# Loading the odd weights and the row weights tap by tap, in nine transfers a batch

## The chip, the core and the metric

One NeuronCore of one Trainium2 chip. The metric is the device time of one execution in microseconds (us); several executions of the kernel are compared by their median.

## The reference

A whitening of 32 images of 16 channels and 56 x 56 pixels, and behind it a deformable 3 x 3 convolution with batch norm and residual. Cut to what matters here (`KK` is 9, the taps of the 3 x 3 window):

```python
om = conv_general_dilated(x, w_off, ...) + b_off          # 27 planes: 9 off_y, 9 off_x, 9 mask logits
off_y, off_x, mask = om[:, :KK], om[:, KK:2 * KK], sigmoid(om[:, 2 * KK:])
py = off_y + hs + ky                                      # where tap k of a pixel is read
px = off_x + ws + kx
sampled = v00*w00 + v01*w01 + v10*w10 + v11*w11           # bilinear, zero outside the image
sampled = sampled * mask
out = einsum('bckhw,ock->bohw', sampled, w) + b           # 16 x 9 values to 16 channels
out = (out - mu) * rsqrt(var + eps) * gamma + beta        # statistics over batch and pixels
return relu(out) + x
```

## The kernel before

All arrays are float32. The kernel runs in stages with a barrier between them: whitening (to about 300 us), the convolution that makes the offsets, the weights of every tap and pixel, written to DRAM (to about 620 us), **the sampling stage** (620 to 2016 us), a correction for far offsets, and the batch norm. The change touches the sampling stage alone.

**The sampling stage** works on the 16 pairs of images one after the other. A pair has 29 steps (`STEPS`), each of two views of 9 taps x 56 columns, an even one and an odd one. Bilinear reading is done by multiplication with tents: 1 - |distance|, zero from a distance of 1 on. A step runs as follows:

- ScalarE (`distance`, line 998) makes the distances of the columns from `place`, VectorE (`cap`, line 1075) turns them into the tents `tent_x`.
- TensorE (`sample`, line 937) multiplies pieces of the image (`stage`) with the tents, 24 matmuls into `ps_even_v` and `ps_odd_v`.
- TensorE spreads the row weights `rows` over the partitions, for the even view into `ps_even_y` (line 912) and for one image of the odd view into `ps_odd_y` (line 920). ScalarE copies `ps_odd_y` into the first third of `odd_y` (line 1007) and `ps_even_v` into `even_v` (line 1013).
- VectorE multiplies samples and weights into `G`: the odd view (`weight_odd`, line 1059), whose second image's weights were loaded into `odd_y` over all 128 partitions, and the even view (`weight_even`, line 1067).
- TensorE reduces `G` over taps and channels (`reduce`, line 956), ScalarE adds the bias (line 1020), and GpSimd stores the result (line 868).

**The loads** are issued by SyncE, one after the other in program order, and every one reads DRAM. They are made for batches of 7 steps (`GROUP`), four to a pair; the 29th step uses small copies. There are two buffers of each kind, so a batch is loaded while the batch before it is worked on, into the buffer that the batch before that has left:

| function | lines | what | transfers a batch | runs in one transfer |
|---|---|---|---|---|
| `load_place` | 784 to 789 | `place`: a column position, the same on 32 partitions | 12 | 32 of 4704 bytes |
| `load_rows` | 791 to 797 | `rows`: row weights, on 48 partitions | 3 | 48 of 4704 bytes |
| `load_wide` | 799 to 803 | the odd weights in `odd_y`, each of 16 rows repeated on 8 partitions | 3 | 128 of 4704 bytes |
| `load_stage` | 811 to 817 | a band of the next pair's image | 4 | 96 of 1024 or 1088 bytes |
| `load_last` | 805 to 809 | odd weights of the 29th step | 3 a pair | 128 of 224 bytes |

A run of 4704 bytes is three taps of 7 rows of 56 pixels (`PIECE`); one tap is 1568 bytes, and the taps lie one behind the other both in DRAM and in the tile.

In the steps of `body` (line 827) SyncE waits before each kind: before `load_place` until the distances of the batch that used the buffer are made (at the batch's sixth step), before `load_rows` until its rows are spread, before `load_wide` until its odd views are weighted (both at the next batch's first step), before `load_stage` until the band was sampled. Ahead of the first pair it issues both batches' loads and then the bands. On the other side TensorE waits for `rows`, ScalarE for `place` and VectorE for the odd weights at the first step of each batch; how many transfers each counts is set by `PER_PLACE`, `PER_ROWS` and `PER_WIDE` in line 752.

Of the kernel before, what the change touches and what calls it, by code (L numbers as in the profile page):

```python
# [19 lines left out]
B, C, H, W = 32, 16, 56, 56  # L20
O = 16
KK = 9
# [6 lines left out]
PAIRS = B // 2  # L29
# [4 lines left out]
WIN = 8  # L34
# [16 lines left out]
GROUP = 7  # L51
BATCH = KK * GROUP * W
# [3 lines left out]
Y_KINDS = 2 * WIN  # L56
# [12 lines left out]
def program(nc, dr):  # L69
# [3 lines left out]
    def dram(name, offset, dims):  # L73

        return bass.AP(tensor=dr[name].tensor, offset=offset, ap=dims)

    def sub(tile, part, parts, offset, dims):

        pitch = tile[:].ap[0][0]
        return bass.AP(tensor=tile[:].tensor, offset=part * pitch + offset, ap=[[pitch, parts]] + dims)  # L80
# [12 lines left out]
    with outer:  # L93
# [397 lines left out]
        with ExitStack() as st:  # L491
# [9 lines left out]
            parts = [sb(f"parts{i}", Y_KINDS * DCH, f32r) for i in range(2)]  # L501
# [184 lines left out]
        with ExitStack() as st:  # L686
# [3 lines left out]
            PIECE = BATCH // 3  # L690
# [9 lines left out]
            rows = [sb(f"rows{b}", BATCH, f32r) for b in range(2)] + [sb("last_rows", ROW, f32r)]  # L700
# [3 lines left out]
            odd_y, last_odd = sb("odd_y", 3 * BATCH), sb("last_odd", 2 * 3 * W)  # L704
# [10 lines left out]
            rows_loaded = [sem(f"rows_loaded{b}") for b in range(3)]  # L715
            place_loaded = [sem(f"place_loaded{b}") for b in range(3)]
            wide_loaded = [sem(f"wide_loaded{b}") for b in range(3)]
# [31 lines left out]

                return image * BATCH + lo // W * GROUP * W + p % GROUP * W, [[GROUP * W, (hi - lo) // W], [1, W]]  # L750

            PER_PLACE, PER_ROWS, PER_WIDE = 12, 3, 3

            def arrived(loaded, transfers, n, it):

# [27 lines left out]
            def _(sp):  # L783
# [6 lines left out]

                def load_rows(pair, n):
                    pitch = rows[n % 2][:].ap[0][0]
                    for ky in range(3):
                        to = bass.AP(tensor=rows[n % 2][:].tensor, offset=ky * PIECE, ap=[[2 * pitch, 3 * Y_KINDS], [1, PIECE]])
                        sp.dma_start(to.bitcast(fp32),
                                     dram("parts", (n * B + pair * 2) * 2 * Y_KINDS * BATCH + ky * PIECE,
                                          [[BATCH, 3 * Y_KINDS], [1, PIECE]])).then_inc(rows_loaded[n % 2], 16)

                def load_wide(pair, n):
                    for ky in range(3):  # L800
                        sp.dma_start(sub(odd_y, 0, 128, (1 + n % 2) * BATCH + ky * PIECE, [[1, PIECE]]),
                                     dram("full", (n * PAIRS + pair) * 2 * WIN * BATCH + ky * PIECE,
                                          [[BATCH, 2 * WIN], [0, C // 2], [1, PIECE]])).then_inc(wide_loaded[n % 2], 16)

                def load_last(pair):
                    for kx in range(3):
# [13 lines left out]
                for n in range(2):  # L820
                    load_place(0, n)
                    load_rows(0, n)
                    load_wide(0, n)
# [707 lines left out]
```

## Time and profile before

| | |
|---|---|
| three runs | 2194.02, 2206.3, 2216.64 us |
| median | 2206.3 us |
| the profiled execution | 2216.39 us, span of its instructions 2214.5 us |
| VectorE busy | 1555.3 us, 70% of the span |
| TensorE busy, matmuls | 1464.9 us, 66% |
| ScalarE busy | 1208.5 us, 55% |
| GpSimd busy | 395.1 us, 18% |
| moved by DMA | 464.84 MB, 210 GB/s over the span |

SyncE only issues transfers and is not counted as busy in the profile; how long it issues and waits is seen in the timeline and in the waits of its queue. The trace names a transfer by tile and source. A transfer is made of packets on the core's 16 DMA engines; the packets under 512 bytes beside the loads are mostly the 4-byte ones with which a transfer reports that it has landed. The queue of kind "instruction" brings the engines' own programs.

### The profile page before, as it was taken

To read this page: it belongs to the slowest core of one execution; us is meant where nothing else is said; L and a number is where in the kernel's file an instruction comes from. 1 tells how busy PE (TensorE), PEld (TensorE's weight loads), DVE (VectorE), ACT (ScalarE), POOL (GpSimd) and SP (SyncE) were. 2 spreads that over 40 slices of the span, in tenths; PEclk is the share of its full clock that TensorE was granted. 3 is DMA by queue.
4 is the path that set the end of the run, shared out by engine and by line. 5 is a ranking of instruction groups with operands and counts; after the bars stand their busy time and mean duration, and the time that the engine had idled before them with its cause. 6 is when DMAs were issued, how large, how long until landed. Compare 5 with 4: busy or idle time off the path is not lost. (4 is left out here: it accounts for less than half of the span.)

```text
span 2214.5 us, 59304 instructions
## 1 busy us (share of the span) xinstructions
PE 1464.9 (66%) x24174; PEld 972.5 (44%) x24175; DVE 1555.3 (70%) x1718; ACT 1208.5 (55%) x1755; POOL 395.1 (18%) x743
## 2 busy tenths in 40 slices
PE   4745994000008888898889898888888888884330
PEld 4633331000005655665566666555656555552110
DVE  5335001998308998998899898887999898885215
ACT  2211224654106777776677777676777776762002
POOL 2000003665011112111111112111212211111000
PEclk9678997555558999999999999999999999997565
DMA  3087786899986999998899998988999999961008
GB/s 122 15 188 196 205 244 166 279 344 316 311 191 170 230 246 227 232 248 222 208 240 235 232 253 218 226 222 210 247 244 229 231 241 227 225 171 26 4 1 357
DMA packets 223021, 464.84 MB, mean 210 GB/s; under 512 B 65212, under 2 KB 155155, under 8 KB 219173
## 3 DMA queue, kind: packets, MB, share of 16 engines
q1 hardware_dynamic: 197200, 425.65, 73.1%
q0 software_dynamic: 20528, 21.23, 3.7%
q10 hardware_dynamic: 5030, 14.25, 2.1%
q8 instruction: 192, 3.15, 0.6%
q14 instruction: 71, 0.58, 0.1%
HBM read 354.00 MB, written 106.91 MB: 208 GB/s over the span
## 5 line engine op out<-in xcount | busy, mean ns | idle before, releaser
L937 PE MATMUL ps_even_v<-tent_x,stage 32*128 32x171 f32 (+3 forms) x5568 | 562.3, 328 | 156.7 <-DVE G L1059 106.0
L1059 DVE TENSOR_TENSOR G<-odd_y,ps_odd_v 128x1008 f32<-128x1008 f32 (+1 forms) x448 | 533.9, 1192 | 173.4 <-PE ps_odd_v L937 165.7
L1013 ACT COPY even_v<-ps_even_v 128x1008 f32<-128x1008 f32 (+2 forms) x464 | 450.9, 972 | 371.1 <-PE ps_odd_v L937 371.1
L937 PEld LDWEIGHTS ps_even_v<-tent_x,stage 32*128 32x128 f32 x5568 | 450.5, 192 | 310.2 <-issue 280.1
L937 PE MATMUL ps_odd_v<-tent_x,stage 32*128 32x171 f32 (+3 forms) x5568 | 564.6, 330 | 13.8 <-issue 13.8
L1067 DVE TENSOR_TENSOR G<-even_v,ps_even_y 128x1008 f32<-128x1008 f32 (+2 forms) x464 | 539.0, 1162 | 3.2 <-PE ps_even_y L912 1.3
L956 PE MATMUL ps_r<-G,conv_w 128*32 128x224 f32 (+3 forms) x9264 | 495.8, 338 | 29.6 <-issue 28.9
L937 PEld LDWEIGHTS ps_odd_v<-tent_x,stage 32*128 32x128 f32 x5568 | 442.5, 192 | 21.5 <-issue 21.5
L920 PE MATMUL ps_odd_y<-rows,sel 32*128 32x504 f32 (+1 forms) x448 | 225.1, 503 | 276.2 <-DMA rows<-scratch_parts 274.6
L868 POOL DMA_DIRECT2D scratch_conv<-res x448 | 216.4, 490 | 1013.2 <-ACT res L1020 977.3
L956 PEld LDWEIGHTS ps_r<-G,conv_w 128*32 128x32 f32 x9264 | 268.3, 110 | 201.7 <-issue 150.6
L998 ACT ACTIVATE dist_x<-place,at 128x504 f32<-128x504 f32 (+1 forms) x448 | 324.1, 724 | 14.4 <-DMA place<-scratch_px 14.4
L1007 ACT COPY odd_y<-ps_odd_y 128x504 f32<-128x504 f32 (+1 forms) x448 | 259.3, 579 | 6.2 <-PE ps_odd_y L920 6.2
L912 PE MATMUL ps_even_y<-rows,sel 32*128 32x504 f32 (+1 forms) x896 | 234.8, 504 | 3.4 <-issue 3.4
L1075 DVE TENSOR_SCALAR tent_x<-dist_x 128x504 f32<-128x504 f32 (+1 forms) x464 | 194.3, 419 | 51.8 <-ACT dist_x L998 50.1
L920 PEld LDWEIGHTS ps_odd_y<-rows,sel 32*128 32x128 f32 x448 | 85.3, 190 | 280.3 <-issue 280.2
L457 PE MATMUL ps_o<-x,woff 128*32 128x392 f32 x1536 | 131.9, 501 | 23.5 <-DMA x<-scratch_xh 23.3
L665 DVE SCALAR_TENSOR_TENSOR px<-ox,column 128x392 f32<-128x392 f32 x18 | 9.3, 560 | 155.9 <-DMA ox<-scratch_om 155.9
L912 PEld LDWEIGHTS ps_even_y<-rows,sel 32*128 32x128 f32 x896 | 92.4, 191 | 32.0 <-DVE G L1067 1.5
L476 ACT ACTIVATE om<-ps_o,boff 128x392 f32<-128x392 f32 x64 | 37.6, 588 | 121.9 <-PE ps_o L457 121.9
L457 PEld LDWEIGHTS ps_o<-x,woff 128*32 128x32 f32 x1536 | 49.7, 110 | 105.5 <-issue 90.0
L656 DVE TENSOR_TENSOR parts<-tent_y,parts 128x6272 fp32r<-128x6272 f32 x9 | 60.2, 6688 | 20.5 <-ACT parts L641 20.5
(158 smaller groups left out, 1037.6 us busy)
## 6 DMA issues: line engine op xcount, KB each, us to landing
place<-scratch_px SPq DMA_DIRECT2D x768, 147.0 KB, 3.6
odd_y<-scratch_full SPq DMA_DIRECT2D x192, 588.0 KB, 9.5
rows<-scratch_parts SPq DMA_DIRECT2D x192, 220.5 KB, 4.8
x<-scratch_xh SPq DMA_DIRECT2D x48, 406.0 KB, 6.1
stage<-scratch_xt SPq DMA_DIRECT2D x192, 96.0 KB, 9.3
scratch_parts<-parts SPq DMA_DIRECT2D x6, 2688.0 KB, 13.6
scratch_om<-om ACTq DMA_DIRECT2D x64, 196.0 KB, 7.2
scratch_full<-tent_y SPq DMA_DIRECT2D x12, 784.0 KB, 9.2
```

The lines of the kernel that those rows point to most:

```text
L457: m = nc.tensor.matmul(ps_o[ch % 2][32 * j:32 * j + 32, 0:CH], woff[:, (2 * kx + i) * 32:(2 * kx + i + 1) * 32], sub(x3[b], 0, 128, (h * H ...
L868: pool.dma_start(dram("conv", (pair * 2 + i) * O * HW + (blk * BLOCK + h * UNIT_ROWS) * W, [[HW, O], [1, UPX]]), res[b][32 * j:32 * j + O, ...
L912: m = nc.tensor.matmul(ps_even_y[:, i * 512 + lo:i * 512 + hi], sel[64 * i:64 * i + 32, :], taps(rows, 64 * i, 32, p, lo, hi), start=True, ...
L920: nc.tensor.matmul(ps_odd_y[:, lo:hi], sel[32:64, :], taps(rows, 32, 32, p, lo, hi), start=True, stop=True).then_inc(odd_spread, 1)
L937: m = nc.tensor.matmul(sub(ps_v[g % 2], 0, 128, i * 512 + lo + first, dims), stage[32 * g:32 * g + 32, j * IMAGE + v * C:j * IMAGE + (v + ...
L956: m = nc.tensor.matmul(ps_r[32 * j:32 * j + 32, first * W:(first + count) * W], conv_w[:, k * 32:(k + 1) * 32], sub(G, 0, 128, slot(it, v ...
L998: nc.scalar.activation(sub(dist_x[(STEPS * it + p) % 2], 0, 128, lo, [[W, (hi - lo) // W], [1, W]]), taps(place, 0, 128, p, lo, hi), ACT.A ...
L1007: nc.scalar.copy(here, sub(ps_odd_y, 0, 128, lo, [[W, (hi - lo) // W], [1, W]])).then_inc(odd_kept, 1)
L1013: nc.scalar.copy(two(even_v[(STEPS * it + p) % 2], ROW, 2 * p), two(ps_v[0], 512, 2 * p)).then_inc(even_kept, 1)
L1059: nc.vector.tensor_tensor(sub(G, 0, 128, slot(it, v) + lo, [[ROW, 2]] + straight), weights, sub(ps_v[1], 0, 128, lo, [[512, 2]] + straight ...
L1067: nc.vector.tensor_tensor(two(G, ROW, v, slot(it, v)), two(even_v[(STEPS * it + p) % 2], ROW, v), two(ps_even_y, 512, v), ALU.mult).then_i ...
L1075: nc.vector.tensor_scalar(tent_x[(STEPS * it + p) % 2][:, lo:hi], dist_x[(STEPS * it + p) % 2][:, lo:hi], 1.0, 1.0, ALU.min, ALU.subtract) ...
```

## The change

`load_rows` and `load_wide` loop over nine taps instead of three groups of three, and each transfer moves runs of one tap, 1568 bytes. The two constants that say how many transfers to count become nine. What is moved, from where, to where, and all waits stay as they were.

```diff
-            PER_PLACE, PER_ROWS, PER_WIDE = 12, 3, 3
+            PER_PLACE, PER_ROWS, PER_WIDE = 12, KK, KK
...
                 def load_rows(pair, n):
                     pitch = rows[n % 2][:].ap[0][0]
-                    for ky in range(3):
-                        to = bass.AP(tensor=rows[n % 2][:].tensor, offset=ky * PIECE, ap=[[2 * pitch, 3 * Y_KINDS], [1, PIECE]])
+                    for tap in range(KK):
+                        to = bass.AP(tensor=rows[n % 2][:].tensor, offset=tap * GROUP * W,
+                                     ap=[[2 * pitch, 3 * Y_KINDS], [1, GROUP * W]])
                         sp.dma_start(to.bitcast(fp32),
-                                     dram("parts", (n * B + pair * 2) * 2 * Y_KINDS * BATCH + ky * PIECE,
-                                          [[BATCH, 3 * Y_KINDS], [1, PIECE]])).then_inc(rows_loaded[n % 2], 16)
+                                     dram("parts", (n * B + pair * 2) * 2 * Y_KINDS * BATCH + tap * GROUP * W,
+                                          [[BATCH, 3 * Y_KINDS], [1, GROUP * W]])).then_inc(rows_loaded[n % 2], 16)
 
                 def load_wide(pair, n):
-                    for ky in range(3):
-                        sp.dma_start(sub(odd_y, 0, 128, (1 + n % 2) * BATCH + ky * PIECE, [[1, PIECE]]),
-                                     dram("full", (n * PAIRS + pair) * 2 * WIN * BATCH + ky * PIECE,
-                                          [[BATCH, 2 * WIN], [0, C // 2], [1, PIECE]])).then_inc(wide_loaded[n % 2], 16)
+                    for tap in range(KK):
+                        sp.dma_start(sub(odd_y, 0, 128, (1 + n % 2) * BATCH + tap * GROUP * W, [[1, GROUP * W]]),
+                                     dram("full", ((n * PAIRS + pair) * 2 * WIN * KK + tap) * GROUP * W,
+                                          [[BATCH, 2 * WIN], [0, C // 2], [1, GROUP * W]])).then_inc(wide_loaded[n % 2], 16)
```

SyncE's program at the start of the stage, before: the loads of two batches and then the bands.

```order
167 L801 DMA odd_y<-scratch_full 128x1x1176 x3
168 L787 DMA place<-scratch_px 32x1176 x12
169 L795 DMA rows<-scratch_parts 48x1176 x3
170 L801 DMA odd_y<-scratch_full 128x1x1176 x3
171 L814 DMA stage<-scratch_xt 32x3x256 x12
```

The same place now (the lines are one further on, since the new text is a line longer):

```order
167 L802 DMA odd_y<-scratch_full 128x1x392 x9
168 L787 DMA place<-scratch_px 32x1176 x12
169 L796 DMA rows<-scratch_parts 48x392 x9
170 L802 DMA odd_y<-scratch_full 128x1x392 x9
171 L815 DMA stage<-scratch_xt 32x3x256 x12
```

Each 3 has become a 9 and each 1176 elements have become 392; 24 more transfers stand ahead of the first band.

SyncE's program for one batch within a pair, now, with what it waits for at each kind:

```order
182 L787 DMA place<-scratch_px 32x1176 [waits x_distant]
183 L787 DMA place<-scratch_px 32x1176 x11
184 L796 DMA rows<-scratch_parts 48x392 [waits even_spread]
185 L796 DMA rows<-scratch_parts 48x392 x8
186 L802 DMA odd_y<-scratch_full 128x1x392 [waits odd_weighted]
187 L802 DMA odd_y<-scratch_full 128x1x392 x8
188 L815 DMA stage<-scratch_xt 32x3x256 [waits sampled]
189 L815 DMA stage<-scratch_xt 32x3x256 x3
```

The order and the waits are those of before; 12 transfers are added between the first `rows` and the band. The programs of TensorE, VectorE, ScalarE and GpSimd have the same instructions in the same order.

## Rows read from the trace of the kernel before

**Rows 1.** The page's costliest groups, VectorE at the odd view.
```profile
L1059 DVE TENSOR_TENSOR G<-odd_y,ps_odd_v 128x1008 f32<-128x1008 f32 (+1 forms) x448 | 533.9, 1192 | 173.4 <-PE ps_odd_v L937 165.7
```
**Rows 2.** Timeline of VectorE: start, duration, engine, line, idle before.
```profile
1065.06 1.20 DVE L1059 TENSOR_TENSOR G<-odd_y,ps_odd_v 128x1008 f32<-128x1008 f32 x1
...
1067.69 1.20 DVE L1059 TENSOR_TENSOR G<-odd_y,ps_odd_v 128x1008 f32<-128x1008 f32 x1
...
1072.98 1.21 DVE L1059 TENSOR_TENSOR G<-odd_y,ps_odd_v 128x1008 f32<-128x1008 f32 x1 [2.64 <-PE ps_odd_v L937]
...
2013.74 0.85 DVE L1067 TENSOR_TENSOR G<-even_v,ps_even_y 128x672 f32<-128x672 f32 x1
```
**Rows 3.** The page's DMA queues: packets, MB, share of 16 engines.
```profile
q8 instruction: 192, 3.15, 0.6%
```
**Rows 4.** Timeline of TensorE: the stage's first matmul, and one in mid-sample.
```profile
661.00 0.46 PE L937 MATMUL ps_even_v<-tent_x,stage 32*128 32x57 f32 x1 [28.00 <-DMA stage<-scratch_xt]
...
1071.99 0.31 PE L937 MATMUL ps_even_v<-tent_x,stage 32*128 32x171 f32 x1 [1.97 <-issue]
```
**Rows 5.** DMA queues in the stretch from 1069 to 1070 us.
```profile
q8 instruction: 1, 0.02, 8.0%
```
**Rows 6.** Timeline of SyncE's queue: start, duration of all issues, line, count.
```profile
678.92 5.95 SPq L787 DMA_DIRECT2D place<-scratch_px  x12
...
1075.00 6.14 SPq L787 DMA_DIRECT2D place<-scratch_px  x12
1081.18 1.79 SPq L795 DMA_DIRECT2D rows<-scratch_parts  x3
1083.02 2.42 SPq L801 DMA_DIRECT2D odd_y<-scratch_full  x3
1085.48 2.00 SPq L814 DMA_DIRECT2D stage<-scratch_xt  x4
...
1945.85 5.43 SPq L787 DMA_DIRECT2D place<-scratch_px  x12
...
1965.23 6.58 SPq L787 DMA_DIRECT2D place<-scratch_px  x12
...
1973.95 1.88 SPq L801 DMA_DIRECT2D odd_y<-scratch_full  x3
```
**Rows 7.** Waits of SyncE's queue, 678 to 1976 us: total, times, longest.
```profile
SPq L787 <- ACT dist_x L998: 301.1, 46, 10.9
SPq L787 <- POOL turn L886: 152.6, 16, 19.1
SPq L814 <- PE ps_odd_v L937: 29.0, 25, 3.5
SPq L801 <- DVE G L1059: 8.1, 15, 1.3
SPq L795 <- PE ps_even_y L912: 7.4, 14, 1.4
```
**Rows 8.** Issues of lines 801 and 807: ns min/median/max, first and last start.
```profile
L801 SPq DMA_DIRECT2D odd_y<-scratch_full x192: 514/598/1603, 628.0 to 1975.2; - x192
...
L807 SPq DMA_DIRECT2D last_odd<-scratch_full x48: 519/598/2092, 656.5 to 1933.1; - x48
```
**Rows 9.** One issue of SyncE's at 1125.23 us, and the queues meanwhile.
```profile
1125.23 1.66 SPq L787 DMA_DIRECT2D place<-scratch_px  x1
...
q8 instruction: 1, 0.02, 4.7%
```
**Rows 10.** The page's DMA issues: KB each, us to landing.
```profile
rows<-scratch_parts SPq DMA_DIRECT2D x192, 220.5 KB, 4.8
```
**Rows 11.** Packets at 650 to 655 us (4704 bytes), 658 to 660 us (1024).
```profile
DMA packets 271, 1.12 MB, mean 225 GB/s; under 512 B 32, under 2 KB 32, under 8 KB 271
...
DMA packets 529, 0.47 MB, mean 235 GB/s; under 512 B 77, under 2 KB 527, under 8 KB 529
```
**Rows 12.** Stretch 1095 to 1100 us: PE, PEld, DVE, ACT, POOL busy, clock, DMA.
```profile
1095.00:1100.00 5.00, 3.12 (x38) 2.74 (x41) 2.43 (x3) 2.09 (x3) 0.78 (x3) 0.50 0.43 78
```

## The prediction

> **What bounds the kernel now.** I read the page first, then VectorE's and TensorE's timelines, then SyncE's queue, which the change alone touches. VectorE paces the sampling stage: where nothing disturbs it, one odd multiplication follows the last after 2.63 us [rows 2], so a pair of 29 steps would take 76.3 us and a batch, a quarter of a pair, 19.1 us. But there are 173.4 us of idle time ahead of line 1059 [rows 1]. Part of it is seen at 1072.98 us: the multiplication starts 2.64 us late, because TensorE stood still in the middle of a sample for 1.97 us with "issue" as the reason, no data missing [rows 2, 4]. One packet of the instruction queue was under way just before, between 1069 and 1070 us [rows 5]; that queue moved 3.15 MB in 192 packets, 16 KB each [rows 3]. I read this as TensorE waiting for its own program, whose packet has to pass through DMA engines that are full of odd weights. So the stage has two paces: VectorE's 19.1 us a batch, and what these stops make of it. From the first `place` group within the pairs at 678.92 us to the last at 1965.23 us there are 61 batches [rows 6], 21.09 us each.
>
> SyncE is not the bound now, but it is near. Its waits add up to 498.2 us [rows 7]; without the first of 19.1 us, which lies ahead of 678.92 us, that is 479.1 / 61 = 7.9 us a batch. It issues for 21.09 - 7.9 = 13.2 us of every batch.
>
> **What the change costs, part by part.**
>
> 1. *Issues added.* Six `rows` and six `odd_y` transfers a batch. Three `rows` take 1.79 us and three `odd_y` 1.88 us where nothing disturbs them [rows 6]; with the gap behind each, 0.63 and 0.64 us from one to the next. Does a shorter run make an issue cheaper? `last_odd` has the form of an odd-weight transfer, 128 partitions, with runs of 224 bytes, and its median is the same 598 ns [rows 8]. So the price stays, and 12 issues cost 6 x 0.63 + 6 x 0.64 = 7.6 us bare.
>
> 2. *What holds an issue up.* Some issues take far longer: one `place` issue 1.66 us, while a packet of the instruction queue was on its way [rows 9]; three `odd_y` took 2.42 us instead of 1.88 [rows 6]. From the least disturbed ones, gaps of 0.04 us with them, a batch would be 5.47 for 12 `place`, 1.83, 1.92, a band of 2.04 [rows 6] and a quarter of three `last_odd`, 0.46 [rows 8]: 11.7 us. SyncE spends 13.2, so 1.5 us go to holds, on 22.75 issues, 0.07 us each. If the new ones are held alike, 12 x 0.07 = 0.8 us come on top. The bounds are 7.6 and 8.4 us; I take 8.3, since a hold belongs to an instruction packet that meets an issue, and SyncE will be issuing all the time. SyncE's batch becomes **13.2 + 8.3 = 21.5 us** (20.8 with the bare price). That is more than 7.9 us of waiting can take in: 7.9 - 8.3 is negative, so SyncE's waits end and its issuing sets the pace, 0.41 us a batch above today's.
>
> The Trainium skill (DMA: Bandwidth & Descriptors, Issuing engines are not separate DMA queues) says that the sequencer's time to initiate a DMA is usually small relative to the DMA itself, by which the twelve issues would cost nothing. The rows disagree: an odd-weight tap is 196 KB, 0.9 us at the 225 GB/s of [rows 11], against 0.64 us to issue it, and a `rows` tap is 73.5 KB, 0.33 us against 0.63.
>
> 3. *The DMA engines.* The bytes stay. Runs of 4704 bytes, the last odd weights before the bands, went at 225 GB/s, and runs of 1024 bytes at 235 [rows 11]; 1568 lies between in length, so I add nothing. The bounds are none and a tenth more time on the 10 MB of a pair (4 us of 85), which slower issuing hides: the engines are filled less densely than before.
>
> 4. *The start.* Ahead of the first band SyncE now issues 24 transfers more. Bands were last in a queue that was already full, and TensorE started at 661.00 us [rows 4]. Issuing takes 5.5 + 5.7 + 5.8 us a batch, 34 for two. The first odd weights are issued at 628.0 us [rows 8], behind 7.3 us of `place` and `rows`, so the stage's issues begin at 620.7 and the bands' will at about 655, and the queue is nearly empty behind them. The `rows` phase leaves the engines idle for a good 1 us. I add 2 us (0 to 4): the first `place` group within the pairs starts at 681.
>
> 5. *The end.* The last batch's loads take 6.4 + 5.9 + 6.3 = 18.6 us from its `place` on; now it is 10.6, to 1975.83. What follows gets shorter. Today VectorE is well behind the loads and finishes at 2014.59 us [rows 2], 38.8 us after the last issue. With SyncE as the bound VectorE waits for each batch; behind the last issue there is a landing of about 4 us (`rows` take 4.8 in a fuller queue [rows 10]), seven steps and the small last one, 20.2 us: 24.2 together.
>
> *Sum.* The stage's last multiplication ends at 681 + 61 x 21.5 + 18.6 + 24.2 = 2035.3 us instead of 2014.6, 20.7 us later: 2 for the start, 25 for the pace, 8 for the last loads, -15 for the tail. Behind it nothing changes. On the profiled execution's own 2216.4 us that is **2237 us**. The median of the runs shown is 2206.3, 10 us under the profiled one; I don't subtract that, because the scatter should come from TensorE's stops, which the new pace would cover, while SyncE's issue time stays. Against the median it is +1.4%. In general the time is 925.6 + 61 x T, with T as SyncE's batch.
>
> *Where the stops go.* VectorE's own 19.1 us leave 2.4 us a batch in which TensorE may stop for free; a batch that falls behind by more can catch up, since SyncE's transfers are early by the 7.9 us that it waits today. If that cover is gone, each microsecond of stops a batch costs 61 us.
>
> **The rivals.** About 1% (22 us) is what a measurement of this kernel can tell from no change.
>
> - *A, faster: the program's packets get through.* An odd-weight transfer puts 8 runs of 4704 bytes on each engine, 37.6 KB; a tap puts 12.5 KB. If an instruction packet waits for the transfer ahead of it, TensorE's stops shrink to a third, and SyncE's holds too. Then a batch is between 19.3 (all issues bare: 11.7 + 7.6) and 20.8 us; the middle, 20.1, gives 2152 us. It decides below T = 20.63 (2184 us). For it speaks that the stop of [rows 4] falls into odd weights; against it, that the hold of [rows 9] falls into `place`, whose transfers put only two runs on an engine. Chance 0.17. The Trainium skill (DMA: Bandwidth & Descriptors, Queues, rings and completion order) has the engine change queues at packet boundaries only, which is this rival's rule. And it holds (Runtime: NRT & Kernel Launch, Instruction fetch mechanics) that a 16 KiB boundary is mostly hidden; the trace's 1.97 us stop differs.
> - *B, no change.* Issues cost the bare 7.6 us or a little more, T is 20.8 to 21.1, and the stops keep today's pace: 2194 to 2213 us, say 2206. Chance 0.16.
> - *C, much slower: the clock.* VectorE and TensorE now wait at each batch's first step. After a stop of TensorE's the granted clock was 0.50 between 1095 and 1100 us, the lower of the two levels (1.2 of 2.4 GHz), and VectorE worked 2.43 of 5 us [rows 12]. If the waits do that in every batch, 3 to 4 steps grow from 2.6 to 3.5 us, the batch's 19.1 becomes 22.6, and 2304 us follow. It decides from T = 21.9 on. Chance 0.10.
>
> **How the numbers follow.** The forecast, SyncE as the bound with 20.9 to 22.1 us a batch (2200 to 2274 us), has 0.57: 0.42 of it above 2228 us (+1%), 0.14 within 1%, 0.01 below. With the rivals: faster 0.17 + 0.01 = 0.18, same 0.16 + 0.14 = 0.30, slower 0.42 + 0.10 = 0.52. The range, 2180 to 2275 us, holds the forecast and B, and the upper edge of A.
>
> **What would show it.** Right: SyncE's waits fall from some 500 us to under 80; `place` groups follow each other every 21.5 us; issues of the taps have a median of 0.59 to 0.60 us; idle time of TensorE moves from mid-sample to each batch's first step, and VectorE's there to DMA or "ps_odd_v". Wrong: taps issued in 0.4 us (then 2206 or less); waits of SyncE still over 200 us (A or B); clock at 0.50 in every batch (C); landing of the odd weights over 12 us, which would make the DMA engines the bound.

## The result

The changed kernel takes 2258.2 us (median of 4 runs, 2253.2 to 2259.7), the kernel before, run on the same chip, 2211.5 (4 runs, 2194.0 to 2220.2): a ratio of 1.0217, with a 95% interval from 1.0149 to 1.0286. So it is slower, as forecast, inside the range of 2180 to 2275 us, and 21 us above the 2237 us; whether by more or less than 2% the interval leaves open. The profiled execution took 2259.1 us, 42.7 more than the profiled one of before.

| | before | after |
|---|---|---|
| median of 4 runs | 2211.5 us | 2258.2 us |
| profiled execution | 2216.39 us, span 2214.5 | 2259.11 us, span 2257.3 |
| VectorE / TensorE matmuls / ScalarE busy | 1555.3 / 1464.9 / 1208.5 us | 1553.6 / 1462.5 / 1207.5 us |
| packets of SyncE's queue | 197200, 425.65 MB, 73.1% of the engines | 277072, 425.69 MB, 65.6% |

The engines' work is the same. What moved is shown by four views of the kernel after.

The page's groups: busy time and mean ns, then the idle time ahead of the group and what ended most of it. The second row answers to [rows 1].

```profile
L938 PE MATMUL ps_even_v<-tent_x,stage 32*128 32x171 f32 (+3 forms) x5568 | 556.9, 329 | 246.4 <-DVE G L1060 219.3
L1060 DVE TENSOR_TENSOR G<-odd_y,ps_odd_v 128x1008 f32<-128x1008 f32 (+1 forms) x448 | 533.8, 1192 | 221.1 <-DMA odd_y<-scratch_full 119.8
```

VectorE's idle time at the odd view rose from 173.4 to 221.1 us, and its cause changed: before, TensorE's samples ended nearly all of it, now the landing of the odd weights ends more than half.

The timeline of SyncE's queue: start, duration of all issues, line, count. It answers to [rows 6].

```profile
676.40 5.43 SPq L787 DMA_DIRECT2D place<-scratch_px  x12
...
1116.92 5.70 SPq L787 DMA_DIRECT2D place<-scratch_px  x12
1122.67 6.37 SPq L796 DMA_DIRECT2D rows<-scratch_parts  x9
1129.08 6.63 SPq L802 DMA_DIRECT2D odd_y<-scratch_full  x9
1135.75 2.00 SPq L815 DMA_DIRECT2D stage<-scratch_xt  x4
1137.80 6.38 SPq L787 DMA_DIRECT2D place<-scratch_px  x12
...
2011.25 5.69 SPq L787 DMA_DIRECT2D place<-scratch_px  x12
2016.97 6.18 SPq L796 DMA_DIRECT2D rows<-scratch_parts  x9
2023.20 5.73 SPq L802 DMA_DIRECT2D odd_y<-scratch_full  x9
```

There is no gap but 0.03 to 0.05 us from one group to the next: SyncE issues without a rest, 20.9 us in the batch shown. From the first `place` group to the last are 61 batches in 1334.85 us, 21.88 us each, 21.09 before. The waits of its queue say the same (total, times, longest; 600 to 2070 us; answers to [rows 7]):

```profile
SPq L787 <- POOL turn L887: 13.1, 1, 13.1
SPq L802 <- DVE G L1060: 9.2, 19, 1.2
...
SPq L815 <- PE ps_odd_v L938: 6.2, 13, 1.0
...
SPq L796 <- PE ps_even_y L913: 3.5, 11, 0.5
SPq L787 <- ACT dist_x L999: 3.1, 8, 0.9
```

The first row lies ahead of 676.40 us, and what is left out ahead of the stage's first loads. Behind it, 22.0 us are left of what was 479.1. The durations of the tap issues (ns, min/median/max; answers to [rows 8]):

```profile
L802 SPq DMA_DIRECT2D odd_y<-scratch_full x576: 514/599/2067, 629.6 to 2028.3; - x192
```

And TensorE's waits between 690 and 1880 us, first after, then before:

```profile
PE ps_even_v L938 <- DVE G L1060: 186.0, 275, 5.6
PE ps_odd_y L921 <- DMA rows<-scratch_parts: 0.3, 1, 0.3
```

```profile
PE ps_even_v L937 <- DVE G L1059: 91.2, 270, 1.5
PE ps_r L956 <- issue: 23.2, 20, 3.3
PE ps_even_v L937 <- issue: 20.1, 14, 2.4
PE ps_odd_v L937 <- issue: 13.8, 11, 2.5
```

Before, TensorE stood still for "issue" some 50 times, 61.4 us with the two small rows that are left out (2.6 and 1.7 us). The trace bears out that these are waits for TensorE's own program: the 43 stops of 0.3 us or more between 680 and 1900 us all end 1.28 to 1.80 us after a packet of the instruction queue has ended (a moment taken at random lies so in 7% of cases), and in e1, e4, e5, e6, e7, e9, e10 and e2 the 209 such stops end 1.25 to 2.06 us after one. After, there is no such row at all. The prediction had named as a sign that TensorE's idle time would leave mid-sample, but it had the stops covered by the new pace and not gone, and its sum has no gain from them. Most of the experiments are about this: what was lost at SyncE is only part of the balance, because something was also won.

### The profile page after: what moved, and what is told of

Its sections match the earlier page's. It is cut to its first block and busy times, and to the rows that moved or that the text cites. A ratio compares the mean times of both kernels' runs of the same rounds, so it can differ in the third digit from the quotient of the medians.

```text
span 2257.3 us, 60072 instructions
## 1 busy us (share of the span) xinstructions
PE 1462.5 (65%) x24174; PEld 978.0 (43%) x24175; DVE 1553.6 (69%) x1718; ACT 1207.5 (53%) x1755; POOL 394.1 (17%) x743
## 3 DMA queue, kind: packets, MB, share of 16 engines
q1 hardware_dynamic: 277072, 425.69, 65.6%
q0 software_dynamic: 20528, 21.23, 3.4%
## 5 line engine op out<-in xcount | busy, mean ns | idle before, releaser
L1060 DVE TENSOR_TENSOR G<-odd_y,ps_odd_v 128x1008 f32<-128x1008 f32 (+1 forms) x448 | 533.8, 1192 | 221.1 <-DMA odd_y<-scratch_full 119.8
L938 PE MATMUL ps_odd_v<-tent_x,stage 32*128 32x171 f32 (+3 forms) x5568 | 557.2, 331 | 0.0
L476 ACT ACTIVATE om<-ps_o,boff 128x392 f32<-128x392 f32 x64 | 37.6, 588 | 120.7 <-PE ps_o L457 118.6
## 6 DMA issues: line engine op xcount, KB each, us to landing
rows<-scratch_parts SPq DMA_DIRECT2D x576, 73.5 KB, 2.7
```

Of the source, the lines that this page charges most:

```text
L938: m = nc.tensor.matmul(sub(ps_v[g % 2], 0, 128, i * 512 + lo + first, dims), stage[32 * g:32 * g + 32, j * IMAGE + v * C:j * IMAGE + (v + ...
L1060: nc.vector.tensor_tensor(sub(G, 0, 128, slot(it, v) + lo, [[ROW, 2]] + straight), weights, sub(ps_v[1], 0, 128, lo, [[512, 2]] + straight ...
```

## The experiments

Every ratio is against the kernel before, run on the same chip; its medians there were 2207.5, 2210.3 and 2207.6 us. T is the time from one `place` group within the pairs to the next, from the first to the last; "stops" is the sum of TensorE's waits for "issue" between 690 and 1880 us.

| kernel | median us | ratio, 95% interval | T us | stops us (times) | landing of `odd_y` us |
|---|---|---|---|---|---|
| before | 2211.5 | 1 | 21.09 | 61.4 (50) | 9.5 |
| after | 2258.2 | 1.0217, 1.0149 to 1.0286 | 21.88 | 0 | 3.5 |
| e1, `rows` by tap alone | 2199.6 | 0.9982, 0.9938 to 1.0026 | 20.80 | 51.0 (48) | 8.0 |
| e2, odd weights by tap alone | 2106.5 | 0.9546, 0.9502 to 0.959 | 19.40 | 3.7 (5) | 4.9 |
| e6, after, `rows` from GpSimd | 2134.6 | 0.9678, 0.9634 to 0.9723 | 19.84 | 16.7 (21) | 6.5 |
| e5, odd weights by two taps | 2165.7 | 0.9806, 0.9737 to 0.9874 | 20.41 | 32.5 (29) | 7.5 |
| e7, odd weights by copy | 2219.6 | 1.0039, 1.0006 to 1.0072 | 21.18 | 51.4 (37) | 7.3 |
| e4, after, `place` in 4 | 2213.5 | 1.0037, 1.0013 to 1.0062 | 21.16 | 65.4 (33) | 4.3 |
| e9, odd weights a step apart | 2199.9 | 0.9967, 0.993 to 1.0004 | 20.95 | 54.4 (46) | 9.1 |
| e10, e2 from two queues | 2266.7 | 1.0255, 1.0171 to 1.034 | 21.95 | 13.8 (14) | 8.0 and 7.0 |
| e8, e2 with another start | 2086.2 | 0.9454, 0.94 to 0.9508 | 19.33 | 1.5 (4) | 4.7 |

**The two halves of the change, each alone: e1 and e2.** In e1 only `load_rows` loops over nine taps, in e2 only `load_wide`, each as in the diff of the change; the constants are these, first e1's, then e2's.

```diff
-            PER_PLACE, PER_ROWS, PER_WIDE = 12, 3, 3
+            PER_PLACE, PER_ROWS, PER_WIDE = 12, KK, 3
```

```diff
-            PER_PLACE, PER_ROWS, PER_WIDE = 12, 3, 3
+            PER_PLACE, PER_ROWS, PER_WIDE = 12, 3, KK
```

> Only the row weights go tap by tap, the odd weights stay in three transfers. Theory (SyncE's issuing is the bound of the changed kernel, and TensorE's stops in mid-sample come from the long odd-weight transfers): SyncE issues for 13.2 + 6 x 0.69 = 17.3 us a batch, less than the 21.1 us that the batch takes, so nothing is bound by it; the stops stay. About 2211 us, 0.99 to 1.01 of the kernel before, SyncE's waits fall from 500 to about 250 us. Rival (the transfers themselves cost, whoever issues them: more packets on the DMA engines): half of the loss of the changed kernel, about 2235 us. Rival (short runs of any kind let TensorE's program through): faster, 2170 us or less.

> Only the odd weights go tap by tap, the row weights stay in three transfers. Theory: SyncE issues for 13.2 + 6 x 0.70 = 17.4 us a batch and is not the bound; the stops of TensorE in mid-sample vanish as in the changed kernel, so VectorE's own 19.1 us (19.5 with small gaps) set the pace: 2216 - 61 x 1.6 = about 2120 us, ratio 0.96, hardly any wait of TensorE for issue above 0.6 us. Rival (the stops vanished in the changed kernel only because SyncE's slower issuing leaves the DMA engines idle): they stay here in part, 2180 to 2211 us. Rival (more packets cost): about 2235 us.

The halves don't share the loss. The row weights by tap alone change nothing that can be measured. The odd weights by tap alone take 4.5% off, far more than the middle of rival A (2152 us) and close to its best case (T of 19.3 us). TensorE's waits in e2, 690 to 1880 us, beside the same view of before above:

```profile
PE ps_even_v L937 <- DVE G L1059: 98.8, 319, 1.4
PE ps_r L956 <- issue: 3.5, 4, 1.7
PE ps_even_v L937 <- issue: 0.2, 1, 0.2
```

The stops are gone, 61.4 us to 3.7, and T is 19.40 us, close to the 19.1 that VectorE needs. And SyncE is not the bound there. The waits of its queue in e2, 690 to 1850 us:

```profile
SPq L787 <- ACT dist_x L998: 88.6, 45, 5.3
SPq L787 <- POOL turn L886: 27.9, 15, 3.8
```

With the smaller rows they come to 133.3 us in 1160 us, which are 59.8 batches: 2.2 us of each 19.40, so SyncE issues for 17.2 us. Six more issues, those of the row weights, take it to the 21.5 us measured in the kernel after. Either half fits; both together don't.

What the stops cost can be put together from the rows. The windows of before and of e2 (length, busy time of TensorE, its weight loads, VectorE, ScalarE and GpSimd, then granted clock, share of the DMA engines, GB/s):

```profile
690.00:1950.00 1260.00, 1094.75 (x20328) 751.70 (x20328) 1116.73 (x1299) 921.88 (x1403) 233.35 (x509) 0.97 0.93 230
```

```profile
690.00:1850.00 1160.00, 1057.76 (x20392) 733.70 (x20390) 1119.34 (x1303) 923.12 (x1408) 231.24 (x508) 1.00 0.95 250
```

The stops of before are 61.4 us in 1190 us, 56.4 batches: 1.1 us a batch, of which 0.1 is left in e2. The granted clock was 0.97 of full speed before and 1.00 in e2. A mean of 0.97 is some 6% of the time at the lower level, and a step at that level took 3.54 us instead of 2.63 (see rival C below), a quarter of the work lost: by that estimate 1.5% of a batch, 0.3 us. The two make some 1.4 of the 1.7 us by which T fell. This is a sum; no run measures the clock's part by itself, and where the last 0.3 us come from is not shown.

**Is it SyncE's issuing that bounds the kernel after: e6.** All transfers of the kernel after are made, from and to the same places, but GpSimd issues the nine of the row weights, behind the same condition.

```diff
+            def load_rows(eng, pair, n):
...
+                    eng.dma_start(to.bitcast(fp32),
...
-                                load_rows(it + (n + 2) // (BATCHES - 1), (n + 2) % (BATCHES - 1))
...
+                                pool.wait_ge(even_spread, STEPS * it + 7 * blk // 2 + 7)
+                                load_rows(pool, it + blk // 4, (blk // 2 + 2) % 4)
```

> The changed kernel, with the nine row-weight transfers a batch issued by GpSimd, which has a queue of its own and is 17% busy; all transfers are those of the changed kernel. Theory: SyncE is left with 21.9 - 6.2 = 15.7 us a batch and is not the bound: about 2120 us, ratio 0.96. Rival (number and shortness of the transfers is the cost, whoever issues them): 2258 us, ratio 1.02. GpSimd's issues may be slower than SyncE's and hold its stores up; if its nine issues and stores came to over 19 us a batch, GpSimd would be the bound.

It takes 2134.6 us, some 5% under the kernel after (ratios 0.9678 and 1.0217). SyncE waits again, and GpSimd has room for its part (SyncE's waits, 690 to 1850 us, where line 796 is now that of `load_place`; then GpSimd's timeline, and the page's two queues: packets, MB, share):

```profile
SPq L796 <- ACT dist_x L1003: 190.9, 45, 7.3
SPq L796 <- POOL turn L883: 60.1, 14, 5.7
```

```profile
1018.74 4.53 POOL L787 DMA_DIRECT2D rows<-scratch_parts  x9
```

```profile
q1 hardware_dynamic: 240208, 382.31, 65.6%
q0 software_dynamic: 38960, 64.62, 12.1%
```

T falls from 21.88 to 19.84 us when nine issues leave SyncE. The bytes are the same, the packets not quite: q1 has 36864 fewer than in the kernel after, 64 for each of the 576 transfers, and q0 only 18432 more (38960 against 20528), 32 for each. If a transfer reports with 16 small packets on either queue, GpSimd's moves its 73.5 KB in 16 packets of 4704 bytes, where SyncE's took 48 of 1568. So e6 by itself doesn't clear the short runs of the row weights; e1 does, where they cost nothing with SyncE waiting for 165.2 us of 1160, and e2, where SyncE has time to spare with the taps of the odd weights. With these two, the loss of the kernel after is issuing time on one queue, and neither the DMA engines nor the short runs. The stops are 16.7 us here, though, and the odd weights land after 6.5 us instead of 3.5: I read this as SyncE's slowness keeping the DMA engines emptier in the kernel after; no run separates it.

**How long may a run be: e5.** The odd weights go in five transfers, of two taps each and a last one of one tap: runs of 3136 bytes, between the 1568 of e2 and the 4704 of before.

```diff
-                    for ky in range(3):
+                    for tap in range(0, KK, 2):
+                        taps = min(2, KK - tap)
...
```

> The kernel before, with the odd weights in five transfers a batch, of two taps (the last of one): 8 runs of 3136 bytes on an engine, 25 KB, between the 37.6 KB of before and the 12.5 KB of one tap. Theory (TensorE's program waits for the share that the transfer ahead has on one DMA engine): stops in mid-sample get shorter and rarer, but stay, as with place in 28 KB shares: 2130 to 2180 us, ratio 0.965 to 0.985. If only SyncE's slower issuing had helped, nearly nothing: 5 issues instead of 3, 2200 us. If there is a threshold above 25 KB, 2106 us as with one tap.

Here the middle stays in the middle: 2165.7 us, T 20.41, and 32.5 us of stops. The doses stand in a row: 1568, 3136, 4704 bytes give 3.7, 32.5 and 61.4 us of stops, 19.40, 20.41 and 21.09 us of T. But the transfer grows with the run while an issue costs the same 0.64 us, so the pace at which SyncE hands bytes over rises too: by an estimate from the sizes and that price, 314, 627 and 941 GB/s, where the engines drain 230 to 250. These three runs can't tell a long run from a pile.

**The run or the transfer's share of an engine: e7.** A tap differs from three taps in two ways: the run is shorter, and one transfer puts less on each DMA engine (12.5 KB instead of 37.6). e7 keeps the share small and makes the run long: eight transfers, each to every eighth partition, 16 runs of 14112 bytes, so one run of 14.1 KB on each engine.

```diff
-                    for ky in range(3):
-                        sp.dma_start(sub(odd_y, 0, 128, (1 + n % 2) * BATCH + ky * PIECE, [[1, PIECE]]),
...
+                    for copy in range(8):
+                        to = bass.AP(tensor=odd_y[:].tensor, offset=copy * pitch + (1 + n % 2) * BATCH,
+                                     ap=[[8 * pitch, 2 * WIN], [1, BATCH]])
...
```

> The kernel before, with the odd weights in eight transfers a batch of 16 partitions, each run 14112 bytes long: every engine gets one run of 14.1 KB a transfer, about the share of a tap's transfer (12.5 KB), but in one long run instead of eight short ones. Theory (the transfer's share on an engine decides): the stops vanish as with single taps, 2106 to 2125 us, SyncE is not the bound (8 issues of about 0.42 us). Rival (the length of a run decides, since an engine changes queues only between runs): runs three times as long as before, so stops at least as in the kernel before, 2200 us or more.

My theory in this expectation fell. TensorE's waits in e7, same window:

```profile
PE ps_r L958 <- issue: 20.5, 15, 4.7
PE ps_odd_v L939 <- issue: 14.3, 9, 3.9
PE ps_even_v L939 <- issue: 13.9, 9, 3.5
```

The share on an engine is that of a tap, and the stops stay (51.4 us, fewer of them and each longer, up to 4.7 us). SyncE's issues are nearly as many as in e2, the landing is shorter than before, and the time is that of before. Bytes are handed over about as fast as in e2, too (220.5 KB every 0.70 us, an estimated 322 GB/s against 314), so here only the long run is left: runs of 14112 bytes make stops even in small shares. For 4704 bytes that is not shown. e2 still loads `place` and `rows` in runs of that length, 528 of the 912 in a batch of before, in transfers of two or three runs an engine, and has 3.7 us of stops. No run loads the odd weights in 4704-byte runs with a tap's share, so how much of the 61.4 us before is the run's length, and how much that eight of them at a time are piled up, stays open. The eight issues took 5.62 us (timeline of SyncE's queue), 0.70 each, and the median issue 589 ns, against 599 for a tap: a run nine times as long doesn't make an issue dearer.

**Long runs somewhere else: e4.** The kernel after, with `place` in four transfers of 32 runs of 14112 bytes instead of twelve of 4704. This takes eight issues a batch from SyncE.

```diff
-                    for ky in range(3):
-                        for g in (0, 2, 1, 3):
...
+                    for g in (0, 2, 1, 3):
+                        sp.dma_start(sub(place[n % 2], 32 * g, 32, 0, [[1, BATCH]]),
...
```

> The changed kernel, with place loaded in four transfers of 32 runs of 14112 bytes a batch instead of twelve of 4704. Theory: SyncE has 8 issues of about 0.53 us less a batch, 21.9 - 4.2 = 17.7 us, and is not the bound any more: VectorE's pace of 19.1 to 19.5 us, about 2120 us, ratio 0.96. If the issue time grows with the length of the run, 2258 us stay. If the bound is the DMA engines' time for the taps, about 2258 us too. If 14112-byte runs hold TensorE's program up as the odd weights did, stops come back: 2150 to 2211 us.

The forecast of the time missed by some 90 us: 2213.5. SyncE does have time to spare again (212.9 us of waits in 1160 us, 3.9 a batch). But the long runs of `place` brought TensorE's stops back (in e4, same window).

```profile
PE ps_r L956 <- issue: 27.6, 16, 3.5
PE ps_even_v L937 <- issue: 23.5, 9, 4.2
PE ps_odd_v L937 <- issue: 13.2, 7, 3.9
```

65.4 us with the smallest row, though the odd weights and the row weights are in runs of one tap. So the stops are not tied to `odd_y`: `place` in runs of 14112 bytes makes them as well. (Its four transfers of 441 KB are also handed over in 1.73 us, so this run doesn't part length and pile either.) It also shows that a cure by fewer, longer issues is the wrong direction in this kernel.

**Does pile-up do it: e9.** In the kernel before, the three odd-weight transfers of a batch are issued a step apart, each behind its own wait, so that no 1.8 MB are handed over at once.

```diff
-                                load_wide(it + (n + 2) // (BATCHES - 1), (n + 2) % (BATCHES - 1))
+                                load_wide(it + (n + 2) // (BATCHES - 1), (n + 2) % (BATCHES - 1), range(1))
+                        if (p - GROUP) % GROUP in (1, 2) and p > GROUP or (p in (0, 1) and it > 0):
...
+                                load_wide(at + (n + 2) // (BATCHES - 1), (n + 2) % (BATCHES - 1), (ky,))
```

> The kernel before, its three odd-weight transfers unchanged (8 runs of 4704 bytes on an engine, 37.6 KB each), but issued one step apart instead of in one go, so that little is queued in front of what comes next. Theory P (what is piled up in the DMA queue holds TensorE's program up; short transfers helped because SyncE cannot issue them faster than they drain): the stops in mid-sample nearly vanish, waits of TensorE for issue fall from 61 us to under 15, and the kernel comes to 2105 to 2130 us. Theory R (length of run or share of a transfer on an engine decides): the stops stay as in the kernel before, about 2200 us.

Nothing changed: 2199.9 us, stops 54.4 us. But the page's row for the landing (KB each, median us) says why this proves little:

```profile
odd_y<-scratch_full SPq DMA_DIRECT2D x192, 588.0 KB, 9.1
```

The transfers still take 9.1 us to land, so the pile in front of the DMA engines was hardly made smaller. What part a pile has stays open. For a part of its own speak e6 and e10: their odd weights have the runs of e2, and their row weights packets of 4704 bytes as in e2, but the odd weights land after 6.5 to 8 us, and the stops are 16.7 and 13.8 us, where e2 has 3.7.

**The issues from a second engine: e10.** As e2, but ScalarE issues taps 5 to 8 of each batch's odd weights within the pairs.

```diff
+                        if p and p % GROUP == 0 and (n + 2 < BATCHES - 1 or not last):
+                            act.wait_ge(odd_weighted, STEPS * it + p)
+                            load_wide(act, it + (n + 2) // (BATCHES - 1), (n + 2) % (BATCHES - 1), range(5, KK))
```

> Odd weights tap by tap and rows in three transfers, as in the fastest kernel with one change so far (2106 us), but four of the nine taps are issued by ScalarE at the same time as SyncE issues the other five. Runs and transfers are the same, only they come faster than they drain. Theory P (pile-up): stops return in part, as in the kernels with a landing of 6.5 to 7.4 us (20 to 33 us of waits for issue), landing of the odd weights 6 to 8 us instead of 4.8, about 2140 us. Theory R (length of run or share of a transfer): no stops, 2106 us; ScalarE has 2.4 us more to do in a batch and room for it.

2266.7 us, the slowest of all and 127 us above the forecast, although SyncE waits a third of the time. The landing (7 to 8 us) came as theory P said and the stops came back in part, 13.8 us, but they are not what costs the time. ScalarE's timeline shows four issues of 0.71 us each between two copies, and the odd copy behind them is late; VectorE's waits (680 to 2050 us) name ScalarE:

```profile
1012.19 2.85 ACTq L784 DMA_DIRECT2D odd_y<-scratch_full  x4
1015.13 0.44 ACT L1007 COPY odd_y<-ps_odd_y 128x336 f32<-128x336 f32 x1 [2.23 <-issue]
```

```profile
DVE tent_x L1079 <- ACT dist_x L998: 123.6, 77, 3.1
```

Issuing time is not free on another engine: it must be one that nobody waits for. GpSimd (395 us busy in all before) is one, ScalarE at each batch's first step is not. The wait for `odd_weighted`, which stands ahead of the four issues in ScalarE's program, is part of that lateness; the rows don't part the two.

**The best version: e8.** e2, with the stage's first loads in another order: the first batch's `place` and `rows`, the first band, then the odd weights, the second band, and the rest.

```diff
+                load_place(0, 0)
+                load_rows(0, 0)
+                load_stage(0, 0)
+                load_wide(0, 0)
...
+                for c in range(2, len(BANDS)):
```

> The odd weights tap by tap and the rows in three transfers, as in the faster kernel of the first runs, and at the start of the stage the first two bands are issued among the first batch's loads instead of behind both batches'. Theory: only the start changes. TensorE's first sample, at about 659 us now, needs place, rows and one band: some 2.8 MB instead of 9 MB at 240 GB/s, so it starts 15 to 20 us sooner, and the odd weights are needed one multiplication later: 2106 - 15 = about 2091 us. If the DMA engines then lack the time for the second batch, the gain is lost again at the eighth step: 2106 us.

The first matmul of the stage in e8, which started at 661.00 us before [rows 4]:

```profile
632.67 0.46 PE L941 MATMUL ps_even_v<-tent_x,stage 32*128 32x57 f32 x1 [0.77 <-DMA stage<-scratch_xt]
```

It starts 23 us earlier than in e2 (655.76 us), and 20 us of that arrive at the end: 2086.2 us, 5.5% under the kernel before and some 7% under the kernel after.

## Why the prediction was right, and where it was off

**The bound.** The forecast mechanism is there: SyncE's waits fell from 479 to 22 us (forecast: from some 500 to under 80), its groups follow each other without a gap, VectorE waits for the landing 47 times in 61 batches, and e6 removes the loss by moving issues elsewhere. The size of the rise was only half of what was measured, though: on the profiled executions 20.7 us were forecast and 42.7 came, on T 0.41 and 0.79 us.

**Step 1, the price of an issue.** Right. The median is 599 ns for 1568 bytes as it was 598 for 4704 [rows 8]. Step 2's holds were also right in sum: 22.0 us of waits over 61 batches are 0.36 us, and 21.88 - 0.36 = 21.5 us of issuing in a batch, which is the 21.5 of the forecast. By the same window before, 679 to 1965 us, SyncE waited for 471.7 us, 7.7 a batch, and issued for 13.4; the twelve issues then cost 8.2 us, 0.68 each, where 8.3 were taken. There is a little luck in this: the 13.2 us were some 0.15 too low, because [rows 7] reach to 1976 us, beyond the last of the 61 batches, and the 8.3 were about as much too high.

The Trainium skill (DMA: Bandwidth & Descriptors, Issuing engines are not separate DMA queues) calls the sequencer's time to initiate a DMA usually small relative to the DMA itself. The trace disagrees for this kernel: an issue took 0.68 us, and issuing was the bound of the stage.

**The term that failed** is "SyncE's waits end". The forecast's T was its pure issuing time. But 22 us of small waits were left, 51 of them up to 1.2 us long: the program has four places a batch at which it waits for another engine, and now and then one is late. That is 0.36 us a batch, 22 us in all, as much as the whole miss of 21 us; the forecast had put this term at nothing. Term by term, on the profiled executions:

| term | forecast | measured | difference |
|---|---|---|---|
| first `place` group within the pairs | 681 us | 676.4 | -4.6 |
| 61 batches | 1311.5 (21.5 each) | 1334.9 (21.88 each) | +23.4 |
| last batch's loads | 18.6 | 17.7 | -0.9 |
| from there to the last multiplication | 24.2 | 27.0 | +2.8 |
| last multiplication of the stage | 2035.3 | 2055.9 | +20.6 |

**Step 3, the DMA engines at no cost.** Right. After, they moved 222 GB/s with a busy share of 0.79, before 230 GB/s with 0.93. Packets of a third of the size kept the engines busy for less time per byte, not more.

**Step 4, the start.** 2 us too much, at the lower edge of its 0 to 4. Two microseconds were added, and the first matmul came earlier, at 658.50 instead of 661.00 us. Most of that has nothing to do with the change: the stage's first load was issued at 618.44 us instead of 620.67. From that issue to the first matmul it is 40.06 us after and 40.33 before, so the 24 issues ahead of the bands cost TensorE's start nothing. I read this as the later issue of the bands being covered by the queue ahead of them, which drained sooner; it wasn't tested. Of the -4.6 us in the table's first row, 2.2 are the earlier start and the rest this step.

**Step 5, the tail.** It is 2.8 us longer, because VectorE did not wait for the last batch: the data of the last load landed at about 2032.4 us (2028.93 and the 3.5 us of a landing), and the batch's first odd multiplication ran at 2035.69 us behind 0.19 us of idle time. VectorE was held up in the batch before, which brings us to rival C.

**Rival C, the clock.** Its mechanism exists, its frequency was overrated. The windows of after around one of the long waits, columns as above:

```profile
1130.00:1135.00 5.00, 4.68 (x91) 3.08 (x86) 4.07 (x5) 3.82 (x7) 1.92 (x4) 1.00 0.75 223
1135.00:1140.00 5.00, 0.55 (x12) 0.12 (x4) 0.83 (x1) 1.60 (x3) 0.00 (x0) 0.78 0.97 280
1140.00:1145.00 5.00, 4.48 (x54) 2.97 (x57) 4.11 (x6) 2.10 (x3) 0.00 (x0) 0.54 0.91 267
1145.00:1150.00 5.00, 4.75 (x98) 2.98 (x91) 4.46 (x7) 3.98 (x7) 1.46 (x4) 1.00 0.61 166
```

and VectorE's timeline over the same stretch:

```profile
1139.17 1.20 DVE L1060 TENSOR_TENSOR G<-odd_y,ps_odd_v 128x1008 f32<-128x1008 f32 x1 [4.98 <-DMA odd_y<-scratch_full]
...
1142.71 1.20 DVE L1060 TENSOR_TENSOR G<-odd_y,ps_odd_v 128x1008 f32<-128x1008 f32 x1 [0.89 <-PE ps_odd_v L938]
```

After 5 us in which TensorE did next to nothing, the granted clock was 0.54 for a stretch, close to the lower level (1.2 of 2.4 GHz), and a step took 3.54 us instead of 2.63. Over the whole stage, 690 to 1950 us, the clock was 0.95, against 0.97 before:

```profile
690.00:1950.00 1260.00, 1059.03 (x19670) 733.08 (x19662) 1080.42 (x1257) 892.09 (x1358) 224.31 (x491) 0.95 0.79 222
```

Since SyncE sets the pace, a slow step costs only where it makes SyncE wait. The last two batches show the same: after a 2.99 us wait at 2014.76 us two steps took 3.54 and 3.96 us, which is why VectorE was late for the last batch.

**Rival A, the program's packets get through.** This is the real lesson of the case. Its first half was right, and stronger than it was put: with odd weights in transfers of one tap, in short runs, TensorE's stops don't shrink to a third, they vanish (0 in after, 3.7 us in e2). Two things were wrong with it. It expected the *size of the transfer's share* on an engine to decide, and e7 shows that a share as small as a tap's doesn't help when it is one long run. And it expected SyncE's holds to shrink with the stops, which it needed to be faster than before; they did not: single issues still take up to 2.07 us, and nine tap issues take 6.4 to 6.7 us where the forecast's bare price gives 5.8. With 21.5 us of issuing a batch the cure had nothing left to give: the 1.7 us that e2 wins in T lie under the 21.9 us of SyncE. The prediction treated A and its own forecast as alternatives; both mechanisms acted, and the slower one set the time. Rival A's trust in [rows 4, 5] was right, and the argument against it, that the hold of [rows 9] falls into `place`, spoke of SyncE's holds and not of TensorE's stops.

The Trainium skill (DMA: Bandwidth & Descriptors, Queues, rings and completion order) says that a DMA engine turns to another queue only at the end of a packet, some number of descriptors long. The doses of e2, e5 and before agree with a wait behind what is already in hand; e7 fits only if the bytes of a run matter too and not just a transfer's share of an engine, and no run here shows the arbitration itself. Its advice to batch DMAs to at least 1 MiB (same page, Bandwidth) points the other way from this case, where all transfers of the stage are smaller than that: e2's of 196 KB beat those of 588 KB by 4.5%.

**Rival B, no change.** Its condition, T of 20.8 to 21.1 us, was missed. With the bare 7.6 us for the issues T would have been 13.4 + 7.6 + 0.36 = 21.4 us, so both the dearer issues (8.2) and the small waits kept it out of reach.

## What to carry to other kernels

Count the issues of a DMA queue as you count an engine's instructions: here each took 0.45 to 0.7 us whatever the length of its runs, and a queue that is 63% full (13.4 of 21.09 us) can't take twelve more. When an engine stands still in mid-work for "issue" while a busy queue moves big transfers of long runs, cut the biggest load first into smaller transfers of shorter runs, and only as far as the issuing queue has room; and when two mechanisms act in opposite directions, try the halves of a change apart. A bound that is computed from pure work needs a few tenths more for the small waits that stay.

## What the runs showed that was not expected

- TensorE's stops for its own program depend on how the loads beside it are cut: 3.7, 32.5 and 61.4 us with odd weights in runs of 1568, 3136 and 4704 bytes and transfers of 196, 392 and 588 KB; 51.4 us with runs of 14112 bytes in transfers of 220.5 KB, 65.4 with such runs in `place`. The instruction queue's packets were the same 192 of 16 KB in each.
- An issue's price did not depend on the length of a run: on 128 partitions 0.60 us (median) at 224, 1568 and 4704 bytes; on 16 partitions 0.59 at 14112 (e7); `place`, on 32 partitions, took 0.45 us at 4704 bytes (5.43 us for 12) and 0.43 at 14112 (four in 1.73 us in e4's timeline). From GpSimd a `rows` tap was 0.50 us, from ScalarE an odd-weight tap 0.71.
- Short runs kept the DMA engines no less productive: 250 GB/s at a share of 0.95 in e2, against 230 at 0.93.
